# A gated delta rule on one core: POOL multiplies the recurrent state by its decays, the vector engine adds the update in one operation

## The chip, the core and the metric

The kernel runs on one core of a Trainium2 chip. The metric is the device time in microseconds (us), from the start to the end of one execution. The program is one launch, written by hand: every engine has its own instruction stream, and all waits are semaphores in the text of the kernel. All data are float32.

## What is computed

One layer of gated delta-rule attention, a layer norm, a 256x256 linear layer and a second layer norm, for 2 sequences of 1024 tokens with 256 channels. There are 16 key heads of 128 channels and 32 value heads of 128 channels, two for each key head. Cut to what matters here:

```
mixed = silu(causal_depthwise_conv4(hidden @ Wqkv.T))        # query, key, value
z, beta = hidden @ Wz.T, sigmoid(hidden @ Wb.T)
g = -exp(A_log) * softplus(hidden @ Wa.T + dt_bias)          # log of the decay
q, k = l2norm(query) / sqrt(128), l2norm(key)
for every token t, per batch and value head (state is 128x128):
    state = state * exp(g_t)
    delta = (v_t - state^T k_t) * beta_t
    state = state + k_t outer delta
    out_t = state^T q_t
x = layernorm(x + (rmsnorm(out) * norm_w * silu(z)) @ Wout.T)
x = layernorm(x + x @ (weight * scale_weight).T + bias)
```

## The kernel before

**Items.** The token loop is done in chunks of 128 tokens. One item is one key head and one chunk, for both batches and both value heads of that key head: 4 units (`U = 4`, unit u is batch u // 2, value head u % 2). There are 16 x 8 = 128 items. Within a chunk the recurrence becomes matrix products and the inverse of a triangular 128x128 matrix for each unit. From one chunk of a head to the next only `state` is carried: per unit a 128x128 matrix, held in the tile `state` as 128 partitions x 512 elements.

**Slots.** The function `slots` runs the same body on every engine: three slots ahead of the loop, then 128 steady slots (two nested loops, with four slots written out in the inner one, so that ring buffers of depth 4 have constant indices). In slot t each engine works on several items at once: `m1 = t + 3` (projection, convolution, gates, decay matrix), `mb = t + 2` (inverse of the diagonal blocks, on POOL), `m2 = t + 1` (the rest of the inverse) and `m3 = t` (everything that needs the state). What belongs to m3 is done in steady slots only.

**The state in slot t.** The tensor engine multiplies it by keys and queries early in the slot (`times_state`, L325 to L329). Late in the slot it computes the update of all four units into one bank (`units(15, p_up, ...)`, L403). The vector engine then waits for `p_up` (L706) and does, for each unit, state = state x decay + update in one 128x128 operation (L707 to L710). The decay of unit u is one number for each item, held in `si[:, r3, 4, u]` on every partition.

**The vector engine's order in a slot.** si copy (L672), v1 (L675), convolution steps (L658) with v2, dl, v3, the gate and ufin between them, three second halves of SiLU (L665), os (L705), the state (L709), eq and var (L712, L715), then tq (L719, waits for ScalarE's squares), rec, bp, wk, kd (L730), vt (L736, which waits for `g_nk` from POOL), mp (L742, four operations), os again (L747, which waits for `g_rstd` from POOL), acc (L759), and then si of the next slot.

**POOL's order in a slot.** `gle` (L836, waits for `d_si`, that is for the si copy of the same slot), `moff` (L840), the second half of `mp` (L842), the inverse of the 16x16 diagonal blocks (L854 to L872: a first product, then 13 pairs of a product at L864 and a subtraction at L868, each waiting for the one before, then a transposed copy), `nk` (L877, an inverse square root), `rstd` (L881, another). Each engine works strictly in the order of its stream.

**The tensor engine.** In slot t it waits for `d_vt` of the slot before ahead of the key projection (L346), for `d_mp` of the slot before ahead of the query projection (L349), and for `d_on` (L747) ahead of the first product with the state (L353). SP's queue issues the copies through device memory (L247 to L266), the first of them when `mp` of the slot before is done.

Of the kernel before, what the change touches and what calls it, by code (L numbers as in the profile page):

```python
# [1 line left out]

# [8 lines left out]
P = 128  # L34
# [3 lines left out]
NV = 2  # L38
U = NB * NV
# [25 lines left out]
def build(nc, xwin, xtok, wall, wab, dtb, alog, normw, wout, fw, fscale, fbias, const, out):  # L65
    ctx = ExitStack()
    with ctx:
        def sb(name, shape, dt=F32):
            return ctx.enter_context(nc.sbuf_tensor(name, shape, dt))

        def sem(name):
            return ctx.enter_context(nc.semaphore(name))
# [2 lines left out]
        xw = sb("xw", [P, NX, KT, NB, WIN])  # L75
        wh = sb("wh", [P, WSLOT])
        wo = sb("wo", [P, KH + 1, NV, HID])
        cst = sb("cst", [P, C_END])
        sc = sb("sc", [P, ITEMS + AHEAD, NSC, U])
        acc = sb("acc", [P, NC, NB, HID])  # L80
        nw = sb("nw", [P, 1])
        state = sb("state", [P, NB, NV, P])
        ident, le, gt = cst[:, C_ID:C_ID + P], cst[:, C_LE:C_LE + P], cst[:, C_GT:C_GT + P]
        ones, off = cst[:, C_ONE:C_ONE + P], cst[:, C_OFF:C_OFF + P]
# [6 lines left out]
        si = sb("si", [P, RING, NSC, U])  # L91
# [22 lines left out]
        nk = sb("nk", [P, NB])  # L114
# [20 lines left out]
        sso, var, rstd = sb("sso", [P, U]), sb("var", [P, U]), sb("rstd", [P, U])  # L135
# [3 lines left out]
        def bank(g, a=None, b=None):  # L139
            v = ps[g % 8][:]  # L140
            if a is None:
                return v
            return v[:, 0:a * b].rearrange("p (a b) -> p a b", a=a)
# [15 lines left out]
            "cvk cvq cv0 cv1 kq v z dl nt v1 v2 v3 u o s tq rec bp wk kd vt mp var on og acc eq si").split())  # L159
        d_tap = [sem(f"dve_tap_{n}") for n in ("k", "q", "v0", "v1")]  # L160

        g_le, g_off, g_pm, g_blk, g_nk, g_rstd, g_step = (
            sem("pool_" + n) for n in "le off p blk nk rstd step".split())
        pre, pre_a, pre_d, pre_p = sem("pre"), sem("pre_act"), sem("pre_dve"), sem("pre_pe")

        def wait(eng, s, value):

            if isinstance(value, int) and value <= 0:
                return
            eng.wait_ge(s, value)  # L170

        def bc(ap, at, n):

            v = ap.unsqueeze(at)
            shape = list(v.shape)
            shape[at] = n
            return v.broadcast_to(shape)

        def by_batch(ap):
            return ap.rearrange("p (b v) -> p b v", b=NB)  # L180

        def slots(eng, body):

            for t in range(-AHEAD, 0):
                body(t, t % RING, t + AHEAD, None)
            with eng.Fori(0, KH) as kh:
                with eng.Fori(0, NC // RING) as lap:
                    for r in range(RING):
                        body(kh * NC + lap * RING + r, r, lap * RING + r + AHEAD, (kh, lap))
# [395 lines left out]
        def _(dve):  # L585
# [53 lines left out]
            def body(t, r, cx, loop):  # L639
                steady = not isinstance(t, int)  # L640
                m1, m2, m3 = t + AHEAD, t + 1, t
                r1, r3 = (r + AHEAD) % RING, r
# [59 lines left out]
                if do3:  # L702
                    dve.wait_ge(p_py, m3 + 1)
                    dve.wait_ge(a_o1, 4 * (m3 + 1))
                    nc.vector.tensor_tensor(os_[:], os_[:], bank(14, U, P), ALU.add).then_inc(d_o, 1)  # L705
                    dve.wait_ge(p_up, m3 + 1)  # L706
                    for u in range(U):  # L707
                        s_u = state[:, u // NV, u % NV]
                        nc.vector.scalar_tensor_tensor(s_u, s_u, si[:, r3, 4, u:u + 1], bank(15, U, P)[:, u],  # L709
                                                       ALU.mult, ALU.add).then_inc(d_s, 1)  # L710

                    nc.vector.tensor_scalar(eq[:], tq[:, r3, NB:2 * NB], 4 * RMS_EPS * 4 * P, None, ALU.mult).then_inc(d_eq, 1)  # L712
                    dve.wait_ge(d_eq, m3 + 1)
                    dve.wait_ge(a_sso, 4 * (m3 + 1))
                    nc.vector.scalar_tensor_tensor(by_batch(var[:]), by_batch(sso[:]), 4.0 / P, bc(eq[:], 2, NV),  # L715
                                                   ALU.mult, ALU.add).then_inc(d_var, 1)
# [48 lines left out]
            nc.vector.memset(nhalf[:], -0.5)  # L765
            dve.wait_ge(in_acc, 32)
            slots(dve, body)


# [53 lines left out]
        @block.gpsimd  # L823
        def _(pool):
            steps = 2 + 2 * (BLK - 2)

            def body(t, r, cx, loop):
                steady = not isinstance(t, int)
                m1, mb, m3 = t + AHEAD, t + 2, t
                r1, rb, r3 = (r + AHEAD) % RING, (r + 2) % RING, r  # L830
                eb_ = (r + 2) % 2


                pool.wait_ge(d_si, m1 + 1)
                wait(pool, p_d, m1)
                nc.gpsimd.tensor_tensor(gle[:], bc(si[:, r1, 0, :], 2, P), bc(le, 1, U), ALU.mult).then_inc(g_le, 1)  # L836
                if steady or mb >= 0:
                    wait(pool, d_mp, 4 * (mb + 1))
                    wait(pool, p_nt, mb - 1)
                    nc.gpsimd.tensor_tensor(moff[:, eb_], mp[:, rb, :, 0, :], bc(off, 1, U), ALU.mult).then_inc(g_off, 1)  # L840

                    nc.gpsimd.tensor_tensor(mp[:, rb, :, 1, :], mp[:, rb, :, 1, :], bc(le, 1, U), ALU.mult).then_inc(g_pm, 1)  # L842

                    pool.wait_ge(lanes_in, 16 * (mb + 1))
                    wait(pool, blocks_via, 32 * mb)
                    done = 0

                    def own():
                        pool.wait_ge(g_step, steps * mb + done)

                    low = cst[0:LANES, C_LOW:C_END].rearrange("p (a b) -> p a b", a=BLK)
                    all1 = bc(cst[0:LANES, C_ONE:C_ONE + BLK], 1, BLK)
                    one = cst[0:LANES, C_ONE:C_ONE + BLK]
                    nc.gpsimd.tensor_tensor(tl[:, 0], lanes[:].rearrange("p a b -> p b a"), low, ALU.mult).then_inc(g_step, 1)  # L854
                    done += 1
                    own()
                    diagonal = tl[:, 0].rearrange("p a b -> p (a b)")[:, 0::BLK + 1]
                    nc.gpsimd.tensor_tensor(diagonal, one, one, ALU.mult).then_inc(g_step, 1)
                    done += 1
                    for j in range(1, BLK - 1):  # L860
                        n = BLK - 1 - j
                        part = prod[:, 0:n * j].rearrange("p (i c) -> p i c", i=n)
                        own()
                        nc.gpsimd.tensor_tensor(part, bc(lanes[:, j, j + 1:], 2, j), bc(tl[:, 0, j, 0:j], 1, n),  # L864
                                                ALU.mult).then_inc(g_step, 1)
                        done += 1
                        own()
                        nc.gpsimd.tensor_tensor(tl[:, 0, j + 1:, 0:j], tl[:, 0, j + 1:, 0:j], part,  # L868
                                                ALU.subtract).then_inc(g_step, 1)
                        done += 1  # L870
                    own()
                    nc.gpsimd.tensor_tensor(tl[:, 1], tl[:, 0].rearrange("p a b -> p b a"), all1, ALU.mult).then_inc(g_blk, 1)  # L872


                pool.wait_ge(d_tq, m1 + 1)
                wait(pool, d_vt, m1)
                nc.gpsimd.tensor_tensor(nk[:], tq[:, r1, 0:NB], half[:, 0:NB], ALU.pow).then_inc(g_nk, 1)  # L877

                if steady:
                    pool.wait_ge(d_var, m3 + 1)  # L880
                    nc.gpsimd.tensor_tensor(rstd[:], var[:], mhalf[:], ALU.pow).then_inc(g_rstd, 1)  # L881

            slots(pool, body)

            part = NC * NB // 2

            def inverse_root(after, h):
                pool.wait_ge(f_eps, 2 * after + h + 1)
                v = lrs[:, part * h:part * (h + 1)]
                nc.gpsimd.tensor_tensor(v, v, nhalf[:, 0:part], ALU.pow).then_inc(f_rs, 1)  # L890

            inverse_root(0, 0)
            inverse_root(0, 1)
            for c in range(NC):

                pool.wait_ge(f_t, c + 1)
                nc.gpsimd.tensor_tensor(acc[:, (c + 1) % NC], acc[:, (c + 1) % NC], bc(brow[:], 1, NB),
                                        ALU.add).then_inc(f_b, 1)
                if c == NC // 2:
                    inverse_root(1, 0)  # L900
            inverse_root(1, 1)
# [61 lines left out]
```

## Time and profile before

| | |
|---|---|
| time, median of 3 runs | 2748.31 us (2747.18 to 2749.17) |
| span of the profiled execution | 2745.0 us |
| PE (tensor engine, matmuls) busy | 2678.9 us, 98% |
| PEld (weight loads, beside matmuls) busy | 2438.2 us, 89% |
| DVE (vector engine) busy | 2430.3 us, 89% |
| POOL busy | 1966.5 us, 72% |
| ACT (ScalarE) busy | 1263.6 us, 46% |
| chain that ended last | PE 95%, DVE 2%, POOL 1% |
| DMA | 81.59 MB, mean 30 GB/s |

The profile is of one execution. The span runs from its first to its last instruction. "Busy" is time in which an engine executes; weight loads are a row of their own. The chain that ended last is found by going back from the last instruction to what released it, again and again. The granted clock is the tensor engine's, as a share of 2.4 GHz.

### The profile page before, as it was taken

Reading aid. Unit: us, or ns where it says so; the run is one execution under the profiler, and the core shown is the slowest. Engines: PE = TensorE matmul, PEld = TensorE weight load, DVE = VectorE, ACT = ScalarE, POOL = GpSimd, SP = SyncE. Lnnn points to the kernel's source line nnn. Section 1 sums busy time; section 2 is a strip of 40 time slices with the busy share of each in tenths; the row PEclk is TensorE's granted clock in tenths of the full one; section 3 lists DMA queues with packets and bytes.
Section 4 is the critical chain, followed back from the end, with each engine's and each line's share of the span. In section 5 each row is a group of like instructions: output and inputs, shape, how many; then the busy total and the mean of one; then the engine's idle time right before and its main releaser. Section 6 shows DMA issues by size and latency. Waiting matters only on the chain.

```text
span 2745.0 us, 63884 instructions
## 1 busy us (share of the span) xinstructions
PE 2678.9 (98%) x17468; PEld 2438.2 (89%) x17468; DVE 2430.3 (89%) x5849; ACT 1263.6 (46%) x4166; POOL 1966.5 (72%) x4696
## 2 busy tenths in 40 slices
PE   4899999999999999999999999999999999999996
PEld 3799999999999999999999999999999999999995
DVE  4799899898998999989989899899998998989988
ACT  2344444444444444454444444444445444444442
POOL 0777777777777777777777777777777777777774
PEclk9899999999999999999999999999999999999998
DMA  4111010111111111111101011010110111111111
GB/s 169 20 36 20 19 36 19 33 22 30 24 20 30 25 30 23 20 30 24 31 19 36 19 24 31 19 36 19 35 21 19 36 19 30 25 30 24 20 30 37
DMA packets 301545, 81.59 MB, mean 30 GB/s; under 512 B 221464, under 2 KB 298584, under 8 KB 301144
## 3 DMA queue, kind: packets, MB, share of 16 engines
q1 hardware_dynamic: 299224, 68.68, 11.5%
q10 hardware_dynamic: 2304, 12.72, 1.4%
q8 instruction: 7, 0.11, 0.0%
q14 instruction: 10, 0.08, 0.0%
HBM read 36.68 MB, written 44.63 MB: 30 GB/s over the span
## 4 chain that ended last, share of the span: by engine, by line
PE 95%; DVE 2%; POOL 1%; issue 1%; DMA 1%; ACT 0%; SPq 0%; POOLq 0%; DVEq 0%
PE bank L315 38%; PE bank L321 17%; PE bank L451 8%; PE bank L327 8%; PE bank L384 8%; PE bank L426 4%; PE bank L423 4%; PE bank L443 2%; PE bank L415 2%; PE bank L409 2%; PE bank L419 2%; PE bank L294 1%; DMA nw<-normw 0%; DVE acc L791 0%; POOL prod L864 0%
## 5 line engine op out<-in xcount | busy, mean ns | idle before, releaser
L864 POOL TENSOR_TENSOR prod<-lanes,tl 32x14 f32<-32x14 f32 (+6 forms) x1820 | 549.2, 302 | 142.5
L868 POOL TENSOR_TENSOR tl<-tl,prod 32x14 f32<-32x14 f32 (+6 forms) x1820 | 490.4, 269 | 142.6 <-POOL prod L864 0.2
L321 PE MATMUL bank<-xw,wh 128*128 (+1 forms) x2096 | 509.9, 386 | 9.3 <-DVE vt L736 6.5
L836 POOL TENSOR_TENSOR gle<-si,cst 128x512 f32<-128x512 f32 x131 | 136.4, 1041 | 428.8 <-DVE si L672 428.8
L321 PEld LDWEIGHTS bank<-xw,wh 128*128 128x128 f32 x2096 | 379.3, 191 | 63.2 <-issue 9.7
L315 PEld LDWEIGHTS bank<-v,n 128*128 128x128 f32 x3072 | 402.8, 191 | 21.6
L315 PE MATMUL bank<-v,n 128*128 128x128 f32 x3072 | 404.6, 275 | 0.0
L658 DVE SCALAR_TENSOR_TENSOR ckq<-bank,wh,ckq 128x256 f32<-128x256 f32 x786 | 365.6, 479 | 12.2 <-ACT ckq L517 2.6
L658 DVE SCALAR_TENSOR_TENSOR cv<-bank,wh,cv 128x256 f32<-128x256 f32 x786 | 342.3, 477 | 4.7
L531 ACT ACTIVATE os<-bank,si 128x128 f32<-128x128 f32 x512 | 146.4, 368 | 338.2 <-PE bank L327 338.2
L522 ACT ACTIVATE n<-bank 128x512 f32<-128x512 f32 x258 | 153.0, 593 | 320.0 <-PE bank L315 320.0
L327 PE MATMUL bank<-state,kq 128*128 128x256 f32 x1024 | 262.9, 379 | 0.0
L384 PE MATMUL bank<-xw,wh 128*128 (+1 forms) x1048 | 248.2, 378 | 0.8 <-DVE ckq L658 0.8
L451 PE MATMUL bank<-wo,og 128*128 x1032 | 245.3, 381 | 0.9 <-DVE og L753 0.9
L517 ACT ACTIVATE ckq<-bank,wh 128x256 f32<-128x256 f32 x262 | 124.3, 475 | 219.8 <-PE bank L321 219.8
L451 PEld LDWEIGHTS bank<-wo,og 128*128 128x128 f32 x1032 | 197.1, 191 | 28.1 <-issue 1.1
L742 DVE SCALAR_TENSOR_TENSOR mp<-bank,bp,dec 128x256 f32<-128x256 f32 x524 | 216.1, 474 | 0.0
L558 ACT ACTIVATE junk<-os 128x128 f32<-128x128 f32 x512 | 152.1, 298 | 133.3 <-DVE os L705 133.3
L384 PEld LDWEIGHTS bank<-xw,wh 128*128 128x128 f32 x1048 | 187.5, 189 | 23.8 <-DVE ckq L658 2.0
L327 PEld LDWEIGHTS bank<-state,kq 128*128 128x128 f32 x1024 | 184.0, 190 | 21.6
L517 ACT ACTIVATE cv<-bank,wh 128x256 f32<-128x256 f32 x262 | 124.4, 475 | 129.4 <-PE bank L321 129.4
L541 ACT ACTIVATE zs<-bank 128x512 f32<-128x512 f32 x131 | 78.3, 598 | 219.7 <-PE bank L384 219.7
(114 smaller groups left out, 5891.6 us busy)
## 6 DMA issues: line engine op xcount, KB each, us to landing
m_rows<-mp SPq DMA_DIRECT2D x130, 256.0 KB, 2.2
tu<-from_lanes SPq DMA_DIRECT2D x1032, 8.0 KB, 1.7
wh<-wall ACTq DMA_DIRECT2D x16, 776.0 KB, 4.3
from_lanes<-tl SPq DMA_DIRECT2D x258, 32.0 KB
wo<-wout SPq DMA_DIRECT2D x1, 4352.0 KB, 22.1
lanes<-m_rows SPq DMA_DIRECT2D x130, 32.0 KB, 1.9
xw<-xwin SPq DMA_DIRECT2D x1, 2882.0 KB, 9.3
out<-acc SPq DMA_DIRECT2D x8, 256.0 KB, 2.3
```

Source lines behind the costliest of these rows:

```text
L315: last = nc.tensor.matmul(bank(g, U, P)[:, u], left(u), right(u), start=True, stop=True)
L321: last = nc.tensor.matmul(bank(g, NB, WIN), w[:, n, k, :], xw[:, cx, k, :, :], start=k == 0, stop=k == KT - 1)
L327: last = nc.tensor.matmul(bank(g, NB, 2 * P)[:, b], kq[:, r3, b, n, :], state[:, b].rearrange("p v d -> p (v d)"), start=True, stop=True)
L384: last = nc.tensor.matmul(zb[:, v], w[:, 4 + v, k, :], xw[:, cx, k, :, TAPS - 1:WIN], start=k == 0, stop=k == KT - 1)
L451: last = nc.tensor.matmul(bank(22, NB, HID)[:, b], og[:, NV * b + v], wo[:, head, v, :], start=v == 0, stop=v == NV - 1)
L517: nc.scalar.activation(dst, bank(g, NB, WIN)[:, :, 0:P], ACT.Copy, scale=taps[:, TAPS * n:TAPS * n + 1]).then_inc(a_tap, 1)
L522: nc.scalar.activation(dst[:], bank(g, U, P), ACT.Copy, scale=scale).then_inc(done, 1)
L558: nc.scalar.activation(junk[:, 4 + u], os_[:, u], ACT.Square, accum_out=sso[:, u:u + 1]).then_inc(a_sso, 1)
L658: nc.vector.scalar_tensor_tensor(dst, bank(g, NB, WIN)[:, :, i:i + P], taps[:, TAPS * n + i:TAPS * n + i + 1], dst, ALU.mult, ALU.add).the ...
L742: nc.vector.scalar_tensor_tensor(mp[:, r1, u], bank(20, 4, P)[:, 2 * (u // NV):2 * (u // NV) + 2], bp[:, u:u + 1], bc(dec[:, u], 1, 2), AL ...
L864: nc.gpsimd.tensor_tensor(part, bc(lanes[:, j, j + 1:], 2, j), bc(tl[:, 0, j, 0:j], 1, n), ALU.mult).then_inc(g_step, 1)
L868: nc.gpsimd.tensor_tensor(tl[:, 0, j + 1:, 0:j], tl[:, 0, j + 1:, 0:j], part, ALU.subtract).then_inc(g_step, 1)
```

## The change

POOL gets one more operation in each steady slot, right behind `gle`: `sdec` = `state` x decay, for all four units in one 128x512 operation, the decays being broadcast along the last dimension. It goes to a buffer of its own and waits for the state of the item before (`d_s`). The vector engine's four 128x128 operations become one 128x512 operation, state = sdec + update. It waits for the new semaphore `g_sd` too. The semaphore `d_s`, on which nothing waited before, now counts one for each item.

```diff
+        sdec = sb("sdec", [P, U, P])
...
                     dve.wait_ge(p_up, m3 + 1)
-                    for u in range(U):
-                        s_u = state[:, u // NV, u % NV]
-                        nc.vector.scalar_tensor_tensor(s_u, s_u, si[:, r3, 4, u:u + 1], bank(15, U, P)[:, u],
-                                                       ALU.mult, ALU.add).then_inc(d_s, 1)
+                    dve.wait_ge(g_sd, m3 + 1)
+                    nc.vector.tensor_tensor(state[:].rearrange("p b v d -> p (b v) d"), sdec[:], bank(15, U, P),
+                                            ALU.add).then_inc(d_s, 1)
...
                 nc.gpsimd.tensor_tensor(gle[:], bc(si[:, r1, 0, :], 2, P), bc(le, 1, U), ALU.mult).then_inc(g_le, 1)
+                if steady:
+
+                    wait(pool, d_s, m3)
+                    nc.gpsimd.tensor_tensor(sdec[:], state[:].rearrange("p b v d -> p (b v) d"), bc(si[:, r3, 4, :], 2, P),
+                                            ALU.mult).then_inc(g_sd, 1)
                 if steady or mb >= 0:
                     wait(pool, d_mp, 4 * (mb + 1))
```

## Rows read from the trace of the kernel before

**Rows 1.** The page's first lines: the span, and busy time by engine.

```profile
span 2745.0 us, 63884 instructions
PE 2678.9 (98%) x17468; PEld 2438.2 (89%) x17468; DVE 2430.3 (89%) x5849; ACT 1263.6 (46%) x4166; POOL 1966.5 (72%) x4696
```

**Rows 2.** Busy time in a stretch: start:end, length, busy by engine, granted clock, DMA.

```profile
200.00:2600.00 2400.00, 2400.00 (x15852) 2195.84 (x15852) 2169.76 (x5206) 1138.15 (x3779) 1772.63 (x4252) 1.00 0.12 26
```

**Rows 3.** Waits, 200 to 2600 us: waiter <- releaser: total us, times, longest.

```profile
POOL gle L836 <- DVE si L672: 347.7, 119, 3.2
...
DVE tq L719 <- ACT junk L564: 91.9, 118, 0.8
```

**Rows 4.** Groups of instructions by line: shapes, count, busy us, mean ns, idle before.

```profile
L709 DVE SCALAR_TENSOR_TENSOR state<-state,si,bank 128x128 f32<-128x128 f32 x512 | 143.7, 343 | 16.6 <-PE bank L315 7.5
...
L689 DVE TENSOR_TENSOR v<-v,bank 128x512 f32<-128x512 f32 x128 | 88.1, 688 | 9.9
```

**Rows 5.** Timeline of POOL, four slots: start us, duration us, line, operation, idle before.

```profile
1522.65 1.04 POOL L836 TENSOR_TENSOR gle<-si,cst 128x512 f32<-128x512 f32 x1 [2.87 <-DVE si L672]
...
1523.65 1.27 POOL L840 TENSOR_TENSOR moff<-mp,cst 128x512 f32<-128x512 f32 x1
...
1524.88 1.27 POOL L842 TENSOR_TENSOR mp<-mp,cst 128x512 f32<-128x512 f32 x1
...
1538.39 0.69 POOL L877 TENSOR_TENSOR nk<-tq,half 128x2 f32<-128x2 f32 x1
...
1542.89 1.04 POOL L836 TENSOR_TENSOR gle<-si,cst 128x512 f32<-128x512 f32 x1 [2.83 <-DVE si L672]
...
1558.59 0.70 POOL L877 TENSOR_TENSOR nk<-tq,half 128x2 f32<-128x2 f32 x1
...
1563.45 1.04 POOL L836 TENSOR_TENSOR gle<-si,cst 128x512 f32<-128x512 f32 x1 [3.19 <-DVE si L672]
...
1579.03 0.69 POOL L877 TENSOR_TENSOR nk<-tq,half 128x2 f32<-128x2 f32 x1
...
1583.54 1.04 POOL L836 TENSOR_TENSOR gle<-si,cst 128x512 f32<-128x512 f32 x1 [2.84 <-DVE si L672]
...
1599.27 0.69 POOL L877 TENSOR_TENSOR nk<-tq,half 128x2 f32<-128x2 f32 x1
...
1603.81 1.04 POOL L836 TENSOR_TENSOR gle<-si,cst 128x512 f32<-128x512 f32 x1 [2.88 <-DVE si L672]
```

**Rows 6.** Timeline of the vector engine in the same slots: the vt operation.

```profile
1539.28 0.68 DVE L736 TENSOR_TENSOR vt<-bank,nk 128x512 f32<-128x512 f32 x1
...
1559.76 0.68 DVE L736 TENSOR_TENSOR vt<-bank,nk 128x512 f32<-128x512 f32 x1
...
1579.93 0.68 DVE L736 TENSOR_TENSOR vt<-bank,nk 128x512 f32<-128x512 f32 x1
...
1600.20 0.68 DVE L736 TENSOR_TENSOR vt<-bank,nk 128x512 f32<-128x512 f32 x1
```

**Rows 7.** Timeline ahead of the steady slots, POOL and DVE: vt waits for nk.

```profile
79.57 0.69 POOL L877 TENSOR_TENSOR nk<-tq,half 128x2 f32<-128x2 f32 x1
...
80.37 0.69 DVE L736 TENSOR_TENSOR vt<-bank,nk 128x512 f32<-128x512 f32 x1 [6.96 <-POOL nk L877]
```

**Rows 8.** Timelines of DVE and POOL: the block inverse beside the SiLU operation.

```profile
1532.65 0.68 DVE L665 SCALAR_TENSOR_TENSOR kq<-kq,ckq 128x512 f32<-128x512 f32 x1
...
1532.67 0.79 POOL L864 TENSOR_TENSOR prod<-lanes,tl 32x54 f32<-32x54 f32 x1
...
1553.26 0.62 POOL L868 TENSOR_TENSOR tl<-tl,prod 32x54 f32<-32x54 f32 x1
```

**Rows 9.** Timeline of PE in the slots ahead of the loop.

```profile
59.53 1.02 PE L423 MATMUL bank<-gle,cst 128*128 128x512 f32 x2
...
70.06 0.63 PE L415 MATMUL bank<-cst,kq 128*128 128x128 f32 x4 [1.30 <-DVE kq L665]
...
71.78 1.92 PE L423 MATMUL bank<-gle,cst 128*128 128x512 f32 x2
```

More of the change, by code:

```diff
@@ L160, in build @@
         d_tap = [sem(f"dve_tap_{n}") for n in ("k", "q", "v0", "v1")]
-        g_le, g_off, g_pm, g_blk, g_nk, g_rstd, g_step = (
-            sem("pool_" + n) for n in "le off p blk nk rstd step".split())
+        g_le, g_off, g_pm, g_blk, g_nk, g_rstd, g_sd, g_step = (
+            sem("pool_" + n) for n in "le off p blk nk rstd sd step".split())
         pre, pre_a, pre_d, pre_p = sem("pre"), sem("pre_act"), sem("pre_dve"), sem("pre_pe")
```

## Prediction

> **What bounds the kernel now.** I read the page's busy line first: PE is busy for 98% of the span, DVE for 89%, POOL for 72% [rows 1]. A share over the whole span hides the stages, so the next view is the busy time of a long stretch inside the loop. From 200 to 2600 us PE is busy for 2400.00 of 2400.00 us, at a granted clock of 1.00 [rows 2]. No steady slot has a gap on PE. DVE has 230 us of idle time there and POOL 627 us. The reader is to see in this that work taken off DVE, by itself, shortens nothing: PE sets the slot. The waits say the same: in that stretch POOL waits 118 times or so, 2.9 us each, for the si copy at the head of the slot, and DVE waits 118 times for 0.78 us ahead of tq, for ScalarE [rows 3]. The length of a slot follows from the start of `gle` at 1522.65 and four slots later at 1603.81: 81.16 us, 20.29 for one [rows 5].
>
> The question is thus not what DVE gains but whether POOL has room. Its idle time of 2.83 to 3.19 us a slot [rows 5] looks like ample room for an operation of about one microsecond. It is the wrong number to look at. POOL begins a slot only when DVE has copied si; DVE copies si only at the end of its own slot; and a little before that end it has to wait for POOL's `nk` (L736 waits for `g_nk`), which POOL issues behind everything else in the slot. So there is a closed loop: si, gle, (sdec), moff, the block inverse, nk on POOL, then vt, mp, os, acc and si on DVE, then gle again. POOL's idle time is the DVE part of this loop, not spare time. What counts is the loop's length against the 20.29 us of PE.
>
> **The loop's length before.** Three pieces, each read from four slots in a row.
> From the start of gle to the end of nk on POOL: 1522.65 to 1538.39 + 0.69 is 16.43; the next three give 16.40, 16.27 and 16.42; sum 65.52 us [rows 5].
> From the start of vt on DVE to the start of the next gle on POOL: 1539.28 to 1542.89 is 3.61; then 3.69, 3.61 and 3.61; sum 14.52 us [rows 5, 6].
> From the end of nk to the start of vt when vt really waits for it: the steady slots don't show this, but one slot ahead of the loop does: nk ends at 79.57 + 0.69 = 80.26, vt starts at 80.37, so 0.11 us [rows 7]; four times, 0.44 us.
> Together 80.48 us for four slots, 20.12 for one, against 81.16 and 20.29 in which they really ran. The loop's slack is 0.68 us in four slots, 0.17 us in one. That is all POOL can take on ahead of nk before the whole kernel gets longer.
>
> **The change part by part.**
> *The new POOL operation.* It lies between gle and moff, ahead of nk, in all 128 steady slots; all of it is in the loop. The trace has no such operation, so I bound it by its neighbours, which have the same 128x512 float32 shape and two inputs. gle takes 1.04 us and moff follows 1.00 us behind it; moff and the mp product take 1.27 us each, at a distance of 1.23 us [rows 5]. What separates them is that gle reads one input with a stride of zero along the last dimension (a number broadcast over 128 elements), as sdec reads its decays, while moff and mp read two inputs element by element. I take gle's: 1.00 us in the stream, and keep 1.23 us as the upper end. Below, nothing in the trace prices a multiplication of this size under 1.00.
> Per slot the loop becomes 20.12 + 1.00 = 21.12 us, which is 21.12 - 20.29 = 0.83 us above PE's slot (with 1.23: 21.35, 1.06 above). In 128 slots 106 us (with 1.23: 136 us).
> The Trainium skill (GPSIMD Engine Reference, Elementwise — side-by-side cycle accounting) puts a two-input tensor_tensor on POOL at about 2.6 cycles an element, and its Specifications section puts the clock at 1.2 GHz. By that, as an estimate, 512 elements take 1.11 us, between the two rows; the sum would be about 120 us in place of 106. Its section on engine selection speaks against moving such an operation to POOL at all. gle's row, at 1.04 us, lies under that price; moff's, at 1.27 us, above.
>
> *The DVE side.* Four operations of 343 ns mean go [rows 4]; one of about 688 ns comes, priced by the 128x512 tensor_tensor with one input in PSUM, as the new one has [rows 4]. 4 x 343 less 688 is 0.68 by durations; since neighbouring instructions overlap a little on this engine, it is no more than that. It buys nothing: the next thing on DVE is the tq operation, which already waits 0.78 us for ScalarE's squares [rows 3]; the wait only grows. Were that cover gone, the gain would still stop at kd, since vt behind it now waits for POOL. This part of DVE's slot, from si to kd, isn't in the loop. I book 0.
>
> *The new waits.* DVE waits for `g_sd` late in the slot; POOL makes sdec as the second operation of its slot, ahead of the whole block inverse. Nothing. POOL waits for `d_s`, the state update of the slot before, which DVE issues ahead of vt, mp, os, acc and si of that same slot: done before POOL may even start gle. Nothing.
>
> *What is moved on POOL and on SP's queue.* moff and mp are a slot or more ahead of their uses on PE (items t + 2 for use as t + 1 and t). The block inverse ends a microsecond later; its DMAs are queued on SP behind the m_rows copy, which waits for the last mp operation on DVE, and that stands behind vt and so behind nk, later than the end of the inverse. No DMA becomes the last wait. The copy of the diagonals to `lanes` starts from mp as before and gains a microsecond until POOL wants it. rstd, right behind nk, takes its place during vt and mp. Each of these moves with the loop. I book 0.
>
> *What is late next.* With the loop at 21.12 us, vt, mp and os on DVE come later than PE wants them for its two projections and the first product with the state. PE then has about 0.83 us of idle time in each slot, somewhere in the first third of it, and catches up no further because DVE's v1, v2 and v3 are tied to the head of DVE's slot.
>
> **The sum.** 128 x 0.83 = 106 us, on the profiled span of 2745.0 us [rows 1]: 2851 us. The median of the runs is 3.3 us above that span, so I give 2748.3 + 106 = 2854 us.
>
> **Collisions of the two engines, the unknown in the range.** When DVE's first SiLU operation starts at 1532.65, with two inputs in SBUF, POOL's product of 54 elements takes 0.79 us, and in another slot, where such a collision falls otherwise, a subtraction of the same size takes 0.62 us [rows 8]. POOL is held up there, twice in a slot, and how much depends on how the two streams lie. The change shifts them by a microsecond. If both come out 0.17 better, the slot gains 0.34 and the sum falls to 128 x 0.49 = 63 us (2811 us). On the other side the dearer operation gives 136 us (2884 us), and another tenth of a microsecond a slot lost to a worse phase 149 us (2897 us). The new DVE operation reads one input from PSUM and so isn't of the kind that met these stalls.
>
> **The rivals.**
> A. *POOL's idle time takes it: not slower.* This holds if something makes vt independent of nk's date, in practice if the loop's real slack is over 1.00 us and not 0.17. For it: 2.9 us of idle time on POOL [rows 3]. Against it: nk ends 0.20 us ahead of vt in the first slot of rows 5 and 6 (1539.08, 1539.28), and the trace has DVE waiting for exactly this semaphore as soon as POOL is late [rows 7]. Time: 2748 us.
> B. *DVE's shorter work pays: faster.* If DVE were what sets the slot, at most 128 x 0.68 = 87 us would go, 2661 us. Against it: PE has no gap to close [rows 2].
> C. *The tensor engine's clock falls.* PE now gets short waits in every slot. Ahead of the loop, where PE waited 1.30 us and again soon after, the same pair of matmuls took 1.92 us in place of 1.02: that is the lower of the two levels, 1.2 instead of 2.4 GHz [rows 9]. If a share x of each slot's PE work ran like that, PE would need 20.29 x (1 + 0.88 x). That passes the loop's 21.12 from x = 0.05 on; at x = 0.10 a slot takes 22.1 us, 229 us more in all, 2977 us. Against it: the waits there were longer and closer together than 0.83 us in 21, with 96% of the slot busy.
> The Trainium skill (TensorE: Matmul & The Clock Gate, The HAM clock gate) says that the clock depends on how busy PE has lately been; the rows fit that, but nothing in the loop of before has a gap on which to try it.
> D. *Something of this isn't as the text says*, for instance that the new operation waits for a date that I misread, at a price I can't give.
>
> **Chances.** Forecast (loop over POOL, 2811 to 2897 us) 0.82; A 0.07; B 0.02; C 0.06; D 0.03, on the slower side. The range is the forecast's own, 2811 to 2897: A, B, C and D outside it hold 0.18. About 0.2% can be told from no change here. Faster 0.02, within 0.2% 0.07, slower 0.91.
>
> **What would show it.** In the profile after: a POOL group `sdec` with a mean near 1.04 us (1.27 at the dear end); `DVE vt <- POOL nk` high among the waits, in about 128 slots, where there was none; the distance from one gle to the next near 21.1 us; PE's busy time in the same stretch down from 100% to 96%, clock still 1.00; POOL's idle time ahead of gle still near 2.9 us, although it has more work: the sign that this was never spare time. The wait ahead of tq grows or stays. The chain that ended last goes over POOL and DVE, not over PE. If PE shows no gap and the slot stays at 20.29 us, the loop is not closed as I think; if vt waits but the slot grows by much over 1.1 us, the collisions or the clock did it.

## The result and the profile after

The changed kernel takes 2837.4 us (median of 4 runs, 2836.78 to 2838.66), the kernel before 2747.7 us beside it. The ratio is 1.0327, with a 95% interval of 1.0312 to 1.0341: the change makes the kernel 3.3% slower, by 89.7 us, or 0.70 us in each of the 128 steady slots. The forecast was 2854 us, with a range of 2811 to 2897.

The first lines of the page after, to be read beside [rows 1], and the shares of the chain that ended last; then the busy time from 200 to 2600 us, beside [rows 2]; then the longest waits of that stretch, beside [rows 3].

```profile
span 2835.9 us, 63756 instructions
PE 2759.4 (97%) x17468; PEld 2406.4 (85%) x17468; DVE 2337.5 (82%) x5465; ACT 1261.8 (44%) x4166; POOL 2080.2 (73%) x4824
...
POOL 62%; issue 27%; POOLq 5%; DVE 3%; PE 1%; DMA 1%; DVEq 0%; ACT 0%; SPq 0%
```

```profile
200.00:2600.00 2400.00, 2393.89 (x15311) 2093.08 (x15309) 2011.73 (x4685) 1098.62 (x3656) 1814.44 (x4228) 1.00 0.12 25
```

```profile
POOL gle L813 <- DVE si L650: 315.7, 114, 2.8
...
DVE vt L713 <- POOL nk L859: 151.4, 115, 1.6
...
DVE tq L696 <- ACT junk L542: 82.4, 115, 0.8
...
PEld bank L299 <- DVE mp L719: 51.1, 115, 0.7
```

Line numbers are 22 lower than before up to the state step, 23 lower from there to gle, and 18 lower behind the new operation. Four things stand in these rows. The chain that ended last, which was 95% PE, is now 62% POOL and 1% PE (its "issue" share of 27% is time in which the engine in the chain waited for nothing that the profile shows). vt on DVE waits for nk in each of the 115 slots of the stretch, 1.3 us each, where in the loop before it didn't wait. The wait ahead of tq is still there, 0.72 us each. And POOL still idles 2.8 us ahead of every gle, although it does an operation more: for work ahead of nk, that idle time was never spare.

PE's matmul row hides what happened to PE: 2393.89 us busy of 2400, which looks full. The weight loads tell it: their busy time falls from 2195.84 to 2093.08 us and they wait for mp (L299 <- L719). The groups by line fit that: the mean of the projections' matmuls (L299, L321 before) goes from 386 to 392 ns and that of their weight loads stays at 191.

The new operations, from the groups by line of the kernel after:

```profile
L817 POOL TENSOR_TENSOR sdec<-state,si 128x512 f32<-128x512 f32 x128 | 133.1, 1040 | 0.0
...
L686 DVE TENSOR_TENSOR state<-sdec,bank 128x512 f32<-128x512 f32 x128 | 88.0, 687 | 12.4 <-PE bank L293 0.2
```

Both cost what their nearest rows before said, 1.04 us for gle [rows 5] and 688 ns for v [rows 4]. One turn of the loop, in POOL's and DVE's timelines of the kernel after:

```profile
1509.59 1.04 POOL L813 TENSOR_TENSOR gle<-si,cst 128x512 f32<-128x512 f32 x1 [2.75 <-DVE si L650]
1510.59 1.04 POOL L817 TENSOR_TENSOR sdec<-state,si 128x512 f32<-128x512 f32 x1
1511.59 1.27 POOL L822 TENSOR_TENSOR moff<-mp,cst 128x512 f32<-128x512 f32 x1
...
1519.49 0.62 POOL L850 TENSOR_TENSOR tl<-tl,prod 32x56 f32<-32x56 f32 x1
...
1520.55 0.78 POOL L850 TENSOR_TENSOR tl<-tl,prod 32x56 f32<-32x56 f32 x1
...
1526.15 0.69 POOL L859 TENSOR_TENSOR nk<-tq,half 128x2 f32<-128x2 f32 x1
...
1530.64 1.04 POOL L813 TENSOR_TENSOR gle<-si,cst 128x512 f32<-128x512 f32 x1 [2.83 <-DVE si L650]
```

```profile
1519.18 0.79 DVE L643 SCALAR_TENSOR_TENSOR kq<-kq,ckq 128x512 f32<-128x512 f32 x1
...
1526.94 0.69 DVE L713 TENSOR_TENSOR vt<-bank,nk 128x512 f32<-128x512 f32 x1 [1.31 <-POOL nk L859]
```

sdec adds exactly the 1.00 us between its own start and that of moff. nk ends at 1526.84, vt starts 0.10 us later, and the next gle starts 3.70 us after vt. From gle to gle it is 21.05 us here; 89.7 us over 128 slots and the 20.29 us of before give 20.99 us for the mean slot.

### The profile page after: what moved, and what is told of

Read it like the earlier page. It is cut to its first block, busy times and chain, and to the rows that moved or that the text cites. A ratio compares the mean times of both kernels' runs of the same rounds, so it can differ in the third digit from the quotient of the medians.

```text
span 2835.9 us, 63756 instructions
## 1 busy us (share of the span) xinstructions
PE 2759.4 (97%) x17468; PEld 2406.4 (85%) x17468; DVE 2337.5 (82%) x5465; ACT 1261.8 (44%) x4166; POOL 2080.2 (73%) x4824
## 4 chain that ended last, share of the span: by engine, by line
POOL 62%; issue 27%; POOLq 5%; DVE 3%; PE 1%; DMA 1%; DVEq 0%; ACT 0%; SPq 0%
POOL tl L850 19%; POOL prod L846 17%; POOL mp L824 6%; POOL sdec L817 5%; POOLq L831 4%; POOL tl L836 4%; POOL moff L822 4%; POOL rstd L863 3%; POOL nk L859 3%; DVE mp L719 1%; POOL tl L840 1%; POOL tl L854 1%; PE bank L272 0%; DVE os L724 0%; DMA nw<-normw 0%
## 5 line engine op out<-in xcount | busy, mean ns | idle before, releaser
L850 POOL TENSOR_TENSOR tl<-tl,prod 32x14 f32<-32x14 f32 (+6 forms) x1820 | 547.6, 301 | 142.6
L846 POOL TENSOR_TENSOR prod<-lanes,tl 32x14 f32<-32x14 f32 (+6 forms) x1820 | 481.0, 264 | 142.6
L299 PE MATMUL bank<-xw,wh 128*128 (+1 forms) x2096 | 540.7, 392 | 17.6 <-DVE vt L713 8.1
L299 PEld LDWEIGHTS bank<-xw,wh 128*128 128x128 f32 x2096 | 369.2, 191 | 111.6 <-DVE mp L719 57.4
L293 PEld LDWEIGHTS bank<-v,n 128*128 128x128 f32 x3072 | 382.0, 191 | 94.8 <-issue 86.3
L293 PE MATMUL bank<-v,n 128*128 128x128 f32 x3072 | 423.6, 281 | 0.0
L362 PE MATMUL bank<-xw,wh 128*128 (+1 forms) x1048 | 248.2, 378 | 1.0 <-DVE ckq L636 1.0
L713 DVE TENSOR_TENSOR vt<-bank,nk 128x512 f32<-128x512 f32 x131 | 90.6, 692 | 176.1 <-POOL nk L859 176.1
L719 DVE SCALAR_TENSOR_TENSOR mp<-bank,bp,dec 128x256 f32<-128x256 f32 x524 | 216.2, 476 | 0.0
L362 PEld LDWEIGHTS bank<-xw,wh 128*128 128x128 f32 x1048 | 187.5, 189 | 24.0 <-DVE ckq L636 2.2
```

Of the source, the lines that this page charges most:

```text
L293: last = nc.tensor.matmul(bank(g, U, P)[:, u], left(u), right(u), start=True, stop=True)
L299: last = nc.tensor.matmul(bank(g, NB, WIN), w[:, n, k, :], xw[:, cx, k, :, :], start=k == 0, stop=k == KT - 1)
L362: last = nc.tensor.matmul(zb[:, v], w[:, 4 + v, k, :], xw[:, cx, k, :, TAPS - 1:WIN], start=k == 0, stop=k == KT - 1)
L719: nc.vector.scalar_tensor_tensor(mp[:, r1, u], bank(20, 4, P)[:, 2 * (u // NV):2 * (u // NV) + 2], bp[:, u:u + 1], bc(dec[:, u], 1, 2), AL ...
```

## The experiments

The first four kernels ran beside the kernel before at a median of 2747.25 us, the last three beside it at 2747.23 us. The theory: the loop gle, block inverse, nk on POOL, then vt, mp, os, acc, si on DVE has become longer than PE's slot, and what POOL does ahead of nk is what counts. The rivals: POOL's total work, or the new waits, or traffic between the engines.

**The same work behind nk.** POOL makes sdec for the next item at the very end of its slot.

```diff
-                    wait(pool, d_s, m3)
-                    nc.gpsimd.tensor_tensor(sdec[:], state[:]..., bc(si[:, r3, 4, :], 2, P), ALU.mult).then_inc(g_sd, 1)
...
                     nc.gpsimd.tensor_tensor(rstd[:], var[:], mhalf[:], ALU.pow).then_inc(g_rstd, 1)
+                if steady or t == -1:
+                    wait(pool, d_s, m3 + 1)
+                    nc.gpsimd.tensor_tensor(sdec[:], state[:]..., bc(si[:, (r + 1) % RING, 4, :], 2, P),
+                                            ALU.mult).then_inc(g_sd, 1)
```

> The same work as in the changed kernel, but POOL makes sdec behind rstd, at the end of the slot before, so it is no longer ahead of nk. Loop theory (vt on DVE waits for nk; only what POOL does ahead of nk counts): the loop is back at about 20.1 us, PE sets the slot at 20.29 us, total 2748 us, within 0.2% of the kernel before; POOL's idle time ahead of gle falls from 2.75 to about 1.8 us; vt no longer waits for nk. Rival (POOL's added work as such, or its traffic beside the other engines, costs the time): stays near 2837 us. Second rival (the shorter vector work pays once POOL is out of the way): under 2742 us.

Measured: 2747.34 us, ratio to before 0.9999 (0.9990 to 1.0008). The timeline of POOL in that kernel:

```profile
1518.80 0.69 POOL L854 TENSOR_TENSOR nk<-tq,half 128x2 f32<-128x2 f32 x1
1519.46 1.01 POOL L858 TENSOR_TENSOR rstd<-var,mhalf 128x4 f32<-128x4 f32 x1
1520.43 1.04 POOL L861 TENSOR_TENSOR sdec<-state,si 128x512 f32<-128x512 f32 x1
1523.57 1.04 POOL L813 TENSOR_TENSOR gle<-si,cst 128x512 f32<-128x512 f32 x1 [2.10 <-DVE si L650]
```

The wait ahead of gle is shorter by about the new operation: 232.3 us for 119 slots from 200 to 2600 us, 1.95 us each, where it was 2.92 [rows 3]. So POOL's idle time can take work that stands behind nk. PE is again busy for 2400.00 of 2400.00 us, and the chain that ended last is 94% PE. Everything else of the change is in this kernel, the shorter vector work too: DVE's busy time in that stretch is 2122.11 us, 47.65 us less than before [rows 2], and buys nothing. So both rivals of this run fall: work and traffic on POOL as such cost nothing, and the vector engine's saving is worth nothing.

**nk earlier.** sdec stays where the change put it. The inverse square root `nk` is made ahead of the transposed copy that ends the block inverse, and no longer behind it.

```diff
+                def norm_keys():
+                    pool.wait_ge(d_tq, m1 + 1)
+                    wait(pool, d_vt, m1)
+                    nc.gpsimd.tensor_tensor(nk[:], tq[:, r1, 0:NB], half[:, 0:NB], ALU.pow).then_inc(g_nk, 1)
...
+                    norm_keys()
                     nc.gpsimd.tensor_tensor(tl[:, 1], tl[:, 0].rearrange("p a b -> p b a"), all1, ALU.mult).then_inc(g_blk, 1)
-                pool.wait_ge(d_tq, m1 + 1)
-                wait(pool, d_vt, m1)
-                nc.gpsimd.tensor_tensor(nk[:], tq[:, r1, 0:NB], half[:, 0:NB], ALU.pow).then_inc(g_nk, 1)
+                if not (steady or mb >= 0):
+                    norm_keys()
```

> sdec stays where the change put it; nk is moved ahead of the transposed copy at the end of the block inverse, which takes 0.84 us. tq is ready before that point. Loop theory: nk ends 0.8 us earlier relative to gle, the loop is 20.98 - 0.81 = 20.17 us, just under PE's 20.29: total 2748 to 2752 us. Rival (it is POOL's total work, which is unchanged, that counts): 2837 us.

Measured: 2745.75 us, ratio 0.9994 (0.9985 to 1.0003), 2 us under the expected 2748 to 2752 us. POOL's and DVE's timelines there:

```profile
1516.19 0.69 POOL L822 TENSOR_TENSOR nk<-tq,half 128x2 f32<-128x2 f32 x1
1516.86 0.85 POOL L860 TENSOR_TENSOR tl<-tl,cst 32x256 f32<-32x256 f32 x1
1520.61 1.04 POOL L813 TENSOR_TENSOR gle<-si,cst 128x512 f32<-128x512 f32 x1 [1.94 <-DVE si L650]
```

```profile
1516.99 0.69 DVE L713 TENSOR_TENSOR vt<-bank,nk 128x512 f32<-128x512 f32 x1
```

POOL does as many operations as in the changed kernel, in nearly the same order, and all of the 90 us are gone. The wait of vt for nk is gone from the list of waits, and the chain that ended last is 96% PE again. But little room is left: in the slot shown vt starts 0.11 us behind the end of nk, as closely as where it waits [rows 7], so the loop is here about as long as PE's slot. Together with the run before this settles the edge: it is the date of nk, and neither sdec's place at the head of the slot nor POOL's load.

**The POOL half alone.** sdec is computed and waited for, but not used; the vector engine keeps its four operations.

```diff
                     dve.wait_ge(g_sd, m3 + 1)
-                    nc.vector.tensor_tensor(state[:]..., sdec[:], bank(15, U, P), ALU.add).then_inc(d_s, 1)
+                    for u in range(U):
+                        s_u = state[:, u // NV, u % NV]
+                        nc.vector.scalar_tensor_tensor(s_u, s_u, si[:, r3, 4, u:u + 1], bank(15, U, P)[:, u],
+                                                       ALU.mult, ALU.add).then_inc(d_s, 1)
...
-                    wait(pool, d_s, m3)
+                    wait(pool, d_s, 4 * m3)
```

> The POOL half of the change alone: sdec is computed and waited for but not used, and the vector engine keeps its four 128x128 operations. Loop theory: the vector engine's state step is outside the loop and hidden by its waits ahead of tq and vt, so 2837 us as with the whole change, within 0.2%. Rival (the shorter vector work gave part of the cost back): up to 128 x 0.43 = 55 us more, 2892 us.

Measured: 2835.18 us, ratio 1.0318 (1.0302 to 1.0334), against 1.0327 (1.0312 to 1.0341) for the whole change: the same. The two halves of the change are now apart: the POOL half costs all of it, the vector half gives nothing.

**Twice.** The new POOL operation is issued a second time, into a spare buffer, with a semaphore of its own.

```diff
+                    nc.gpsimd.tensor_tensor(spare[:], state[:]..., bc(si[:, r3, 4, :], 2, P), ALU.mult).then_inc(g_sp, 1)
```

> The new POOL operation twice (the second into a spare buffer). Loop theory: the loop is already the bound, so the second operation costs its full 1.00 us in each of 128 slots: 2837 + 128 = 2965 us, less or more up to 20 us if the collisions of POOL with the two SiLU operations fall otherwise. The slope (1.00 per slot) and the first operation's 0.70 then give a slack before of about 0.3 us. Rival (a cost that follows from the wait for the state or from the new semaphores, not from the duration): about 2837 us.

Measured: 2964.0 us, ratio 1.0790 (1.0774 to 1.0807). The second operation costs (2964.0 - 2837.4) / 128 = 0.99 us a slot, its full distance in the stream. The wait of vt grows with it, from the groups of waits between 200 and 2600 us:

```profile
DVE vt L716 <- POOL nk L864: 250.5, 109, 2.6
```

That is 2.30 us each, 0.98 more than after the change.

**Half.** POOL multiplies units 0 and 1 only; the vector engine adds those in one 128x256 operation and does units 2 and 3 as before.

```diff
-                    nc.gpsimd.tensor_tensor(sdec[:], state[:]..., bc(si[:, r3, 4, :], 2, P), ALU.mult).then_inc(g_sd, 1)
+                    nc.gpsimd.tensor_tensor(sdec[:, 0:NV], state[:, 0], bc(si[:, r3, 4, 0:NV], 2, P), ALU.mult).then_inc(g_sd, 1)
```

> Only the first two units go over POOL (128x256); the vector engine adds those in one operation and does the other two as before. Estimate of the POOL operation from the 1.04 us at 512 elements and 0.20 us at 14: 0.61 us, some 0.57 in the stream, 0.43 less than the full one. Loop theory: cost in each slot is the part beyond a small slack, so 0.70 - 0.43 = 0.27 us a slot, 2747 + 35 = 2782 us, 20 us either way for the collisions. Rival (a fixed cost for any added operation or wait ahead of moff): about 2837 us. Rival (all of it fits into POOL's 2.9 us of idle time): 2747 us.

Measured: 2777.44 us, ratio 1.0111 (1.0095 to 1.0128). The start of POOL's slot there:

```profile
1519.37 0.61 POOL L821 TENSOR_TENSOR sdec<-state,si 128x256 f32<-128x256 f32 x1
1519.94 1.27 POOL L826 TENSOR_TENSOR moff<-mp,cst 128x512 f32<-128x512 f32 x1
```

It adds 0.57 us to the stream and costs 30.2 / 128 = 0.24 us a slot. The shares of the chain that ended last, and the busy time from 200 to 2600 us:

```profile
POOL 58%; issue 30%; POOLq 5%; DVE 4%; PE 1%; DMA 1%; DVEq 0%; ACT 0%; SPq 0%
```

```profile
200.00:2600.00 2400.00, 2400.00 (x15671) 2151.07 (x15670) 2073.81 (x5027) 1123.87 (x3740) 1801.43 (x4325) 1.00 0.12 25
```

The kernel is 1.1% slower and the chain goes over POOL, yet the matmul row is full to the last hundredth, as it was before [rows 2]. Of PE's two rows only that of the weight loads falls, from 2195.84 to 2151.07 us.

**Two full inputs.** POOL multiplies the state by a 128x512 tile of constants instead of by four broadcast numbers.

```diff
-                    nc.gpsimd.tensor_tensor(sdec[:], state[:]..., bc(si[:, r3, 4, :], 2, P), ALU.mult).then_inc(g_sd, 1)
+                    nc.gpsimd.tensor_tensor(sdec[:], state[:]..., cst[:, 0:U * P].rearrange("p (u d) -> p u d", u=U),
+                                            ALU.mult).then_inc(g_sd, 1)
```

> The new POOL operation multiplies the state by a 128x512 tile of constants instead of by four numbers broadcast over 128 elements each, so both of its inputs are read element by element; the result is wrong, the shape the same. Theory of the two prices (a broadcast input makes it 1.04 us, a full one 1.27 us): 0.23 us more in each slot, all of it in the loop, 2837 + 29 = 2866 us. Rival (moff and the mp product are dearer for another reason, such as their strides): 2837 us.

Measured: 2864.06 us, ratio 1.0422 (1.0405 to 1.0440). Its group by line:

```profile
L817 POOL TENSOR_TENSOR sdec<-state,cst 128x512 f32<-128x512 f32 x128 | 162.7, 1271 | 0.0
```

1271 ns in place of 1040, with the same output, the same place and the same neighbours: it is the broadcast input that makes the multiplication cheaper, not the strides of moff.

The four doses now stand in one table. "Added" is the time that the new work takes in POOL's stream ahead of nk; it is the distance from the start of the (first) new operation to the start of moff, in each kernel's own timeline.

| new work on POOL | added, us a slot | cost, us a slot | added less cost |
|---|---|---|---|
| half | 0.57 | 0.24 | 0.33 |
| the change | 1.00 | 0.70 | 0.30 |
| two full inputs | 1.23 | 0.91 | 0.32 |
| twice | 2.00 | 1.69 | 0.31 |

A straight line of slope one, with 0.3 us a slot that nobody pays. That is more than the slack of 0.17 us that the prediction read from the trace of before; where the rest comes from stands further below.

**The collisions.** As in the run with the operation twice, but two of the vector engine's SiLU operations read their second input from PSUM.

```diff
-                silu2(flat(kq[:, r1]), flat(ckq[:]), a_thkq, d_kq)
+                dve.wait_ge(a_thz, m1 + 1)
+                silu2(flat(kq[:, r1]), bank(12), a_thkq, d_kq)
...
-                silu2(flat(vch[:]), flat(cv[:]), a_thv, d_v)
+                silu2(flat(vch[:]), bank(12), a_thv, d_v)
...
-                pe.wait_ge(d_z, m1 + 1)
+                pe.wait_ge(d_v, m1 + 1)
```

> As with the new POOL operation twice, but two of the three SiLU operations on the vector engine (keys and queries; values) take their second input from a PSUM bank, so that no large vector operation reads two inputs from SBUF beside the block inverse. The values computed are wrong there; the number and size of the operations are the same. Collision theory (POOL is held while a vector operation with two SBUF inputs runs): in the run with the operation twice, POOL's two held operations take 0.85 and 0.77 us instead of about 0.27 and 0.28, 1.07 us a slot in all, and all of it is in the loop: 2964 - 128 x 1.07 = 2827 us, and no POOL operation of the inner inverse is over 0.4 us. Rival (the long ones are something of POOL's own, such as code or semaphores): stays at 2964 us with the same long operations.

Measured: 2850.24 us, ratio 1.0372 (1.0355 to 1.0389), 113.8 us less than with the operation twice, 0.89 us a slot. The groups of the inner block inverse, first of the kernel with the operation twice, then of this one:

```profile
L851 POOL TENSOR_TENSOR prod<-lanes,tl 32x14 f32<-32x14 f32 (+6 forms) x1820 | 543.5, 299 | 142.6
L855 POOL TENSOR_TENSOR tl<-tl,prod 32x14 f32<-32x14 f32 (+6 forms) x1820 | 481.8, 265 | 142.6
```

```profile
L856 POOL TENSOR_TENSOR tl<-tl,prod 32x14 f32<-32x14 f32 (+6 forms) x1820 | 470.2, 258 | 142.5
L852 POOL TENSOR_TENSOR prod<-lanes,tl 32x14 f32<-32x14 f32 (+6 forms) x1820 | 448.3, 246 | 142.5
```

Together they fall by 106.8 us with the same instructions, and in the slot that begins at 1497.22 no product or subtraction takes over 0.29 us. The vector engine's first SiLU operation starts 9.60 us after gle in that slot, at 1506.82, so it still runs beside the block inverse. The kernel before has the same contrast within one slot: the first SiLU operation, with both inputs in SBUF, has the product of 0.79 us beside it [rows 8], and the second, which reads its second input from PSUM, has this subtraction:

```profile
1533.25 0.68 DVE L665 SCALAR_TENSOR_TENSOR zs<-zs,bank 128x512 f32<-128x512 f32 x1
...
1533.54 0.28 POOL L868 TENSOR_TENSOR tl<-tl,prod 32x54 f32<-32x54 f32 x1
```

So a vector operation with two inputs in SBUF does hold POOL, and in this kernel that costs 0.83 us a slot (106.8 / 128), all of it in the loop: the two profiled executions, at 2962.79 and 2856.46 us, differ by 106.3 us. The expectation of 2827 us was 23 us too low. It took the price from one slot (0.85 and 0.77 us, 1.07 us of delay), and this slot is a dear one: in four other slots of that kernel the held operations take 0.61 and 0.76 us. At 0.83 us a slot it would have been 2857 us, 7 us above the median; the four runs of this kernel spread over 8 us (2848.57 to 2856.46), and what the rest of the difference is was not tried. The Trainium skill (GPSIMD Engine Reference, Specifications) says that POOL's interfaces to SBUF are shared with VectorE, with contention from instructions that have two SBUF inputs; the trace agrees, with 0.83 us a slot.

## Why the prediction was right, and by how much it was off

*What bounds the kernel before, and the closed loop.* Right. The two runs that put sdec behind nk, or nk ahead of the copy, give back everything, and the idle time ahead of gle behaves as foretold: nearly unchanged by work ahead of nk (2.77 us each after, 315.7 / 114, against 2.92), shortened by work behind it (1.95 with sdec there, 1.97 with the copy there). One step of the reading was weaker than it looked. The prediction took "no steady slot has a gap on PE" from the matmul row, 2400.00 of 2400.00 us, and the kernel with half the operation shows the same 2400.00 while POOL's loop sets its slot. That row alone can't tell who bounds. What does tell is that vt never waited for nk in the steady slots, that the chain that ended last was 95% PE, and that less vector work buys nothing even with sdec out of the way.

*The price of the new POOL operation*, taken from gle because of the broadcast input: 1.00 us in the stream, measured 1.00. The upper end (1.23 for two full inputs) is real too, as an operation that the change didn't make. The estimate of 1.11 us from the 2.6 cycles an element of the Trainium skill (GPSIMD Engine Reference, Elementwise — side-by-side cycle accounting) lies between the two durations, 0.07 us above the broadcast form and 0.16 us below the full one, and the measured durations decide.

*The vector side at 0.* Right: the half without it costs the same, and the kernel that has it without a longer loop gains nothing within 0.1%.

*The new waits, SP's queue, the inverse's DMAs at 0.* Nothing speaks against it: with sdec behind nk, or nk ahead of the copy, all of these waits are in place and the time is that of before. They weren't tried one by one.

*The term that was off: the collisions, which the sum put at nothing.* The sum had 1.00 us less a slack of 0.17, so 0.83 us a slot and 106 us; measured are 0.70 and 90 us. The prediction read the slack from the trace of before, with the collisions between POOL and the two SiLU operations as they fell there. After the change they fall a little better. From gle to the end of nk, four slots in a row from 1509.59 on take 17.25, 17.36, 17.25 and 17.19 us, 69.05 in all; less 4.00 for sdec that is 65.05, where [rows 5] had 65.52, so 0.12 us a slot of the missing 0.13. A part of it is seen directly: the products and subtractions of the inner inverse take 1028.6 us in all (547.6 and 481.0) against 1039.6 before (549.2 and 490.4), 0.09 us a slot. The rows show how: DVE's kq operation began 10.00 us after gle before the change [rows 5, 8] and begins 9.59 us after it now, while POOL is in the middle of an operation; it takes 0.79 instead of 0.68 us, and POOL's next operation loses 0.34 us instead of 0.51.

The other doses agree. The same products and subtractions take 1021.8 us with half, 1024.9 with two full inputs and 1025.3 with the operation twice, so 0.14, 0.11 and 0.11 us a slot less than before. Added to the slack of 0.17 that is 0.26 to 0.31 us for the four doses, against the 0.30 to 0.33 of the table; 0.02 to 0.04 us a slot stays without a source. The prediction had the better arrangement as its lower bound, with up to 0.34 us a slot. That it came out at 0.13 us, inside the range, was not worked out. Why it holds through all four doses was not tried.

*The share of PE.* The prediction wanted 96% for PE's busy time and it is 99.7% (2393.89 of 2400). The row was the wrong one to look at, for the reason above; the mechanism stands. The gap is in the weight loads, 87.2% of the stretch after against 91.5% before. The matmul row falls to 96.6% (2317.96 of 2400) only with the operation twice, where a slot is 1.69 us longer. The granted clock of the stretch stayed at 1.00, so rival C didn't happen, even with the operation twice (0.992 over the whole span against 0.992 before).

*The chain that ended last* goes over POOL as foretold.

## What to carry to other kernels

Before giving work to an engine that looks idle, ask what it is idle for. If its idle time ends with a release by an engine that itself waits for it, the two form a loop, and the room is the length of the bounding engine's round less that of the loop, here 0.3 us and not 2.9. Of these 0.3 us, 0.17 could be read from the trace of before. Then look for a place for the work behind the last operation that anybody waits for: the same multiplication cost 90 us ahead of nk and nothing behind it.

## What the runs showed of the hardware

- A two-input multiplication on POOL of 128x512 float32 took 1.04 us with one input broadcast along the last dimension and 1.27 us with two full inputs; at 128x256 with the broadcast it took 0.61 us.
- A vector operation of 0.68 us with two SBUF inputs lengthened a POOL operation of 0.27 us to between 0.61 and 0.85 us, and was itself lengthened to 0.79 us where it came during one. The same operation with its second input in PSUM did neither (0.68 us, and no operation of the inner inverse over 0.29 us in the slot shown).
- The matmul row showed 100.0% busy (half) and 99.7% (the change) in stretches whose slots were 0.24 and 0.70 us longer than before with the same matmuls; the weight loads' row fell from 91.5% to 89.6% and 87.2%.
